# Picks in 32 of 34 scan rounds, an exact two-part bf16 run-end table, and the late product's weights prepared in mid-scan

### Which function is being tuned?

```python
h = batch_norm(x @ w1.T + b1, g1, bt1)
m = jax.ops.segment_max(h[src] - h[dst], dst, num_segments=N)
hg = jax.nn.gelu(batch_norm(jnp.concatenate([h, m], -1) @ wg.T + bg, gg, btg))
x = x + batch_norm(hg @ w2.T + b2, g2, bt2) + x_normed
x = x + experts(layernorm(x))      # 8 experts, three layers each, weighted by a softmax
```

### Which lines change?

- Picks serve rounds 1 to 32 (made in rounds 0 to 31), so 128 steps instead of 120 are picked and eight gathers fewer are issued.
- The run-end table is held as two bf16 parts (low 7 bits, the rest) whose sum is exact; a look is four bf16 matmuls instead of two in fp32. The looks start two rounds later. Three more integer and copy operations make the parts ahead of the scan.
- The late product's weights are loaded into the experts' split buffers from round 17 on, subtracted in four pieces in rounds 18 to 21, and split in rounds 22 and 23; the bias product is made in round 18.
- Buffers move: the product's columns no longer share space with its weights.

```diff
-PK = PG - 2
+PK = PG
...
-FIRSTG, BLOCKG = NG, 4
+FIRSTG, BLOCKG = 3 * NG, 4
+EARLY = 2 * NE + 1
+PIECEW = 256
...
+                def table(t, mask):
+
+                    dve.tensor_scalar(dig[:], dst_i[:], mask, None, ALU.bitwise_and)
+                    dve.drain()
+                    dve.tensor_copy(t[:, :, 0:Q], dig[:].rearrange("p (b n) -> p b n", n=Q))
                     dve.drain()
...
+                    elif c == 2:
+                        bounds()
+                    elif c == 3:
+                        table(tabl, P - 1)
+                    elif c == 4:
+                        table(tabh, FAR + 1 - P)
...
-            for i in range(PG):
+            for i in range(ROUNDS):
                 body(i, i % 2, (i // 2, i % 2) if i < 2 * NE else None)
...
+                def late_high():
+                    act.wait_ge(s_wd, 4)
+                    for k in range(KC):
+                        r = act.activation(wah[:, k, :], war[k][:], ACT.Copy, scale=dv("a1", k))
+                    r.then_inc(s_wah, 1)
...
+                    if i == EARLY + 5:
+                        late_high()
...
                 result(PK)
-                act.wait_ge(s_xs, 32 * 2 * NE)
                 act.wait_ge(s_count, NT)
...
-                act.wait_ge(s_wa, 32)
-                act.wait_ge(s_wd, 1)
-                for k in range(KC):
-                    r = act.activation(wah[:, k, :], war[:, k, :], ACT.Copy, scale=dv("a1", k))
-                r.then_inc(s_wah, 1)
...
-                    if i == PK:
-                        sp.wait_ge(s_xs, 32 * 2 * NE)
-                        sp.wait_ge(s_acc0, PK)
-                        sp.dma_start(war[:], io["wgT"][:, 0:KC, :]).then_inc(s_wa, 16)
-                        sp.dma_start(wbq[:], io["wgT"][:, KC:2 * KC, :]).then_inc(s_wa, 16)
+                        if g == 4 and i == EARLY:
+                            sp.wait_ge(s_xs, 32 * 2 * NE)
+                            for k in range(KC):
+                                sp.dma_start(war[k][:], io["wgT"][:, k, :]).then_inc(s_wa, 16)
+                        if g == 4 and EARLY <= i < EARLY + 4:
+                            subtrahend(i - EARLY)
...
+                def late_weight(j):
+                    dve.wait_ge(s_wbq, 16 * j + 16)
+                    piece = war[j // 2][:, j % 2 * PIECEW:(j % 2 + 1) * PIECEW]
+                    dve.tensor_tensor(piece, piece, wbq[:], ALU.subtract).then_inc(s_wd, 1)
...
-                        if i == PK + 1 and g == 2:
-                            dve.wait_ge(s_bgxp, 1)
...
+                        if EARLY + 1 <= i <= EARLY + 4 and g == 3:
+                            late_weight(i - EARLY - 1)
+                        if i == EARLY + 6 and g == 3:
+                            late_low()
...
+                        if q == NG * (EARLY + 1):
+                            late_shift()
                         for b in range(2):
-                            r = pe.matmul(ps[:, b, 0:Q + 1], sel[:], tab[:, 2 * h + b, :], start=True, stop=True)
+                            pe.matmul(ps[:, b, 0:Q + 1], sel[:], tabh[:, 2 * h + b, :], start=True, stop=False)
+                            r = pe.matmul(ps[:, b, 0:Q + 1], sel[:], tabl[:, 2 * h + b, :], start=False, stop=True)
                         r.then_inc(s_win, 1)
...
```

More of the change, by code:

```diff
@@ L74 @@
 assert NCH * TPC == NT and WIN * P >= E and (P - 1) * WIN < E and 4 * Q == WIN and PG * NPE == P and SLOTS * NG == NT
-assert FIRSTG + BLOCKG * NT == NG * (PK - 1) and PK % 2 == 0 and PK >= 2 * NE
+assert (NG * (EARLY + 1) - FIRSTG) % BLOCKG == 1 and FIRSTG + BLOCKG * NT == NG * (PK - 1) and PK % 2 == 0 and PK >= 2 * NE
 class Plan:
@@ L235, in build @@
         places = sub(free0, ("zT", MAT), ("gT", 2 * MAT), ("ring", 0), ("src", WIN * 4), ("pen", WIN * 4), ("oh", SLOTS * NPE * P * 4),
-                     ("part", PW * 4 + 4096), ("part_hi", PW * 4), ("free", 0))
+                     ("acc", KC * NPE * P * 4), ("part", PW * 4), ("part_hi", PW * 4), ("free", 0))
         gT = plan.at("gT", [P, NCH, GM, CW], F32, places["gT"])
@@ L274, in build @@
                  ("nodeneg", NT * 4), ("from", NT * 4), ("upto", NT * 4), ("next", 64), ("fixi", 64), ("iof", P * 4), ("ones", P * 4))
-        tab = plan.at("tab", [P, 4, Q + 1], F32, p2["tab"])
+        tabh = plan.at("tabh", [P, 4, Q + 1], BF16, p2["tab"])
+        tabl = plan.at("tabl", [P, 4, Q + 1], BF16, p2["tab"] + 8 * (Q + 1))
         junk = plan.at("junk", [P, 2, Q], BF16, p2["junk"])
-        junk4 = plan.at("junk4", [P, 4, Q], BF16, places["part"])
-        sel = plan.at("sel", [P, P], F32, p2["sel"])
+        dig = plan.at("dig", [P, WIN], I32, places["acc"])
+        sel = plan.at("sel", [P, P], BF16, p2["sel"])
         iof = plan.at("iof", [P, P], F32, p2["iof"])
@@ L292, in build @@
         dst_i = plan.at("dst_i", [P, WIN], I32, places["oh"])
-        assert WIN * 4 <= SLOTS * NPE * P * 4 and WIN * 4 <= PW * 4 + 4096
+        assert WIN * 4 <= SLOTS * NPE * P * 4 and WIN * 4 <= KC * NPE * P * 4 + PW * 4
         rowg = plan.at("rowg", [P, C], F32, high_place(6) + 3 * KC * C * 4)
@@ L472, in penalties, with bounds @@
                     dve.drain()
-                def table():
-                    dve.tensor_copy(tab[:, :, 0:Q], dst_i[:].rearrange("p (b n) -> p b n", n=Q))
+                def bounds():
                     dve.tensor_copy(dstz, dst0)
                     dve.tensor_copy(dstn, next_i[:])
+                    dve.tensor_copy(dig[:].bitcast(F32), dst_i[:])
                     dve.drain()
                     dve.memset(dstz[0:1, :], 0.0)
-                    dve.tensor_scalar(junk4[:], tab[:, :, 0:Q], dst0, None, ALU.is_equal, ALU.add, accum_out=first_len)
+                    dve.tensor_scalar(dig[:].bitcast(F32), dig[:].bitcast(F32), dst0, None, ALU.is_equal, ALU.add, accum_out=first_len)
+                    dve.drain()
+                def table(t, mask):
+                    dve.tensor_scalar(dig[:], dst_i[:], mask, None, ALU.bitwise_and)
+                    dve.drain()
+                    dve.tensor_copy(t[:, :, 0:Q], dig[:].rearrange("p (b n) -> p b n", n=Q))
                     dve.drain()
@@ L525, in _ @@
                         penalties()
-                    elif c == 1:
-                        table()
+                    elif c == 2:
[4 more added lines that the diff above has]
+                        table(tabh, FAR + 1 - P)
             @block.tensor
@@ L571, in build @@
         part = plan.at("part", [P, PW], F32, places["part"])
+        assert places["part_hi"] == places["part"] + PW * 4 and 2 * PW * 4 >= 3 * 512 * 4
+        assert places["zT"] + STEPS * C * 4 + 512 * 4 + PIECEW * 4 <= places["gT"]
+        wah = plan.at("wah", [P, KC, 512], F32R, places["part"])
+        wa_at = (places["zT"] + STEPS * C * 4, places["part"] + KC * 512 * 4)
+        war = [plan.at(f"war{k}", [P, 512], F32, at) for k, at in enumerate(wa_at)]
+        wal = [plan.at(f"wal{k}", [P, 512], F32R, at) for k, at in enumerate(wa_at)]
+        wbq = plan.at("wbq", [P, PIECEW], F32, places["zT"] + STEPS * C * 4 + 512 * 4)
         part_hi = plan.at("part_hi", [P, PW], F32R, places["part_hi"])
@@ L575, in build @@
         wrap = plan.at("wrap", [P, P], F32, p2["ids"] + P * 4)
[L576 to L585, removed]
+        accT = plan.at("accT", [P, KC, NPE * P], F32, places["acc"])
+        zs_at = (places["oh"], p2["tab"], places["oh"] + 2 * KC * CUT * 4)
+        assert zs_at[2] + 2 * KC * CUT * 4 <= places["part"] and zs_at[1] + 2 * KC * CUT * 4 <= p2["ids"]
+        zs = [plan.at(f"zs{j}", [P, 2, KC, CUT], F32R, at) for j, at in enumerate(zs_at)]
         w = sub(places["oh"], ("tailT", KC * P * 4), ("scan", KC * P * 4), ("fix", C * 4), ("rowx", 3 * P * 4))
@@ L600, in build @@
         s_row, s_c4, s_c5, s_c6, s_c7, s_p2d = (sem(f"s_c{k}_") for k in range(6))
-        s_wa, s_wd, s_bgx, s_bgxp, s_wah, s_wal, s_A, s_aev = (sem("s2_" + k) for k in "wa wd bgx bgxp wah wal A aev".split())
+        s_wa, s_wbq, s_wd, s_bgx, s_wah, s_wal, s_A, s_aev = (sem("s2_" + k) for k in "wa wbq wd bgx wah wal A aev".split())
         s_fsd = sem("s_fsd")
@@ L771, in keep, with subtrahend @@
                         sp.dma_start(wsp[q, :, a * EW + h * PW:a * EW + (h + 1) * PW], t).then_inc(s_xs, 16)
+                def subtrahend(j):
+                    if j:
+                        sp.wait_ge(s_wd, j)
+                    sp.dma_start(wbq[:], io["wgT"][:, KC + j // 2, j % 2 * PIECEW:(j % 2 + 1) * PIECEW]).then_inc(s_wbq, 16)
                 def body(i, h, piece):
@@ L796, in _ @@
                 rounds(body)
-                for i in (PG, PG + 1):
-                    for g in range(NG):
-                        store(i, g)
                 for g in range(NG):
@@ L839, in count, with late_bias, late_low @@
                         dve.tensor_copy(cnt[:, 2, t:t + 1], ps[:, 1, Q:Q + 1]).then_inc(s_count, 1)
+                def late_bias(t):
```

(32 more changed lines are left out.)

### What did one profiled run look like?

One profiled execution on the slowest core, in us unless ns is written; L12 is line 12 of the kernel. 1 busy time (PEld: TensorE's weight loads), 2 busy tenths in 40 slices (PEclk: granted clock), 3 DMA queues, 4 the chain that ended last, 5 costly groups with the idle time before them and its releaser, 6 DMA issues. The chain is left out here.

```text
span 3618.8 us, 38106 instructions
## 1 busy us (share of the span) xinstructions
PE 2902.8 (80%) x13907; PEld 2411.8 (67%) x13907; DVE 2016.0 (56%) x3943; ACT 1888.1 (52%) x2623; POOL 1507.6 (42%) x1538
## 2 busy tenths in 40 slices
PE   6378888888788878888787773218889999999998
PEld 6266666666666666666666663217778999999998
DVE  5275555556565655565565555331885555555544
ACT  5255555555565655555565552115156566556554
POOL 1446656566656656656655657651310000000000
PEclk9599889899898988999998986558989999999999
DMA  7345555555555545555555546551122424433331
GB/s 228 88 172 194 201 181 194 183 200 204 191 182 192 199 167 182 176 166 183 173 171 170 183 165 205 200 171 34 53 89 86 135 88 136 136 116 107 115 115 63
DMA packets 165040, 560.27 MB, mean 155 GB/s; under 512 B 31318, under 2 KB 68502, under 8 KB 157684
## 3 DMA queue, kind: packets, MB, share of 16 engines
q1 hardware_dynamic: 87204, 354.70, 26.7%
q0 software_dynamic: 77648, 203.13, 19.6%
HBM read 320.71 MB, written 237.00 MB: 154 GB/s over the span
## 5 line engine op out<-in xcount | busy, mean ns | idle before, releaser
L644 POOL DMA_INDIRECT ring<-runs,src_i x1444 | 1422.7, 985 | 975.6 <-DVE ring L814 493.7
L1037 PE MATMUL ps<-oh,zhl 128*128 128x512 f32 x2940 | 1261.6, 429 | 372.4 <-ACT oh L671 275.0
L1039 PE MATMUL ps<-oh,zhl 128*128 128x512 f32 x2940 | 1216.3, 414 | 1.0 <-issue 1.0
L666 ACT ACTIVATE oh<-ids,nodeneg 128x512 fp32r<-128x512 f32 x840 | 596.4, 717 | 835.1 <-PE ps L1039 412.6
L1037 PEld LDWEIGHTS ps<-oh,zhl 128*128 128x128 f32 x2940 | 597.7, 203 | 566.4 <-ACT oh L671 312.6
L820 DVE TENSOR_SCALAR oh<-ps,nodef 128x512 fp32r<-128x512 f32 x630 | 471.1, 748 | 789.7 <-PE ps L1039 422.5
L814 DVE SCALAR_TENSOR_TENSOR ring<-ring,pen 128x256 f32<-128x256 f32 x1564 | 753.6, 482 | 139.7 <-DMA ring<-runs,src_i 68.2
L1039 PEld LDWEIGHTS ps<-oh,zhl 128*128 128x128 f32 x2940 | 597.8, 203 | 136.0 <-issue 1.8
L671 ACT ACTIVATE oh<-oh,ones 128x512 fp32r<-128x512 f32 x840 | 574.5, 707 | 0.0
L1603 ACT ACTIVATE av<-ps,vecs 128x896 f32<-128x896 f32 x224 | 246.2, 1099 | 330.1 <-PE ps L193 330.0
L1751 DVE TENSOR_TENSOR h2l<-av,h2h 128x896 fp32r<-128x896 f32 x112 | 122.2, 1092 | 203.6 <-ACT h2h L1605 203.6
(11 more groups left out here) (294 smaller groups left out, 3588.7 us busy)
## 6 DMA issues: line engine op xcount, KB each, us to landing
runs<-ring SPq DMA_DIRECT2D x136, 896.0 KB
fw<-wsp SPq DMA_DIRECT2D x56, 1536.0 KB, 6.5
runs<-ring SPq DMA_DIRECT2D x102, 768.0 KB
ring<-runs,src_i POOLq DMA_INDIRECT x1444
ids<-srcT_d SPq DMA_DIRECT2D x30, 256.0 KB
res_d<-x_all SPq DMA_DIRECT2D x7, 896.0 KB
y<-res_d SPq DMA_DIRECT2D x7, 896.0 KB, 7.3
part<-in_Wx SPq DMA_DIRECT2D x16, 384.0 KB
```

Source lines behind the costliest of these rows:

```text
L644: pool.indirect_dma_start(ring[:, k, :], None, runs[0:N, :], bass.IndirectOffsetOnAxis(ap=src_i[:, STEPS * i + k:STEPS * i + k + 1], axis= ...
L666: act.activation(oh[:, v, :], ids[:, bass.ds(h, 1), :].rearrange("p a n -> p (a n)"), ACT.Abs, bias=nodeneg[:, bass.ds(SLOTS * g + v, 1)]) ...
L1037: pe.matmul(ps[:, two + k, :], z_hi(g)[:, v, cols], oh[:, v, :], start=g == 0 and v == 0, stop=False, skip_group_check=True)
L1039: r = pe.matmul(ps[:, two + k, :], z_lo(g)[:, v, cols], oh[:, v, :], start=False, stop=False, skip_group_check=True)
```

### What were the times without the change?

| | |
|---|---|
| time, median of 3 | 3611.86 us (3610.73 to 3614.86) |
| profiled execution: time, span | 3620.59 us, 3618.8 us |
| PE, DVE, ACT, POOL busy | 80%, 56%, 52%, 42% |
| gathers `ring<-runs,src_i` | 1444, mean 985 ns |
| looks `ps<-tab,sel` | 98, in 392 matmul records |
| running maxima `ring<-ring,pen` | 1564, mean 482 ns |

### What did the forecast say?

No single engine was taken to fill the scan; PE and the gathers wait for each other. Terms -34 + 17 - 5 + 9 = -13 us gave 3599 us, range 3558 to 3636 us.

### Faster or slower?

Change in run time: +0.36%.

The changed kernel took 3631.59 us (median of 23 runs, 3616.58 to 3640.93), the kernel before 3619.18 us on the same chips (23 runs, 3597.12 to 3634.28). The ratio is 1.0036, with a 95% interval of 1.0022 to 1.005: slower by 0.36%, some 13 us. The profiled execution had a span of 3639.8 us, against 3618.8 us, so it shows 21 us where the medians show 12.

What follows compares the result with a forecast made beforehand.

Steps and rivals of the forecast that it cites:

- 34 us back from shorter table looks: Scan: each of 98 looks frees 0.6 us of PE, about 59 us if PE alone paced; 34 us counted.
- 12 us lost by two more rounds with picks: Scan end: rounds 30 and 31 go from 54 + 59 us to 2 x 65, +17 us; round 32 gives -5 us.
- about 9 us lost by a late product that starts later: Late product: perhaps one piece of fourteen done by the scan's end instead of two or more, +6 to +12 us.
- The reading of ScalarE's waits: Ahead of the scan's end: ACT does one short operation per 16 us, whatever is ready, so early weights gain little.
- the half of it that was credited to the end time: Scan rounds: PE and gathers wait for each other, so a little over half of 59 us, 34 us, reaches the end.
- The forecast's own way to the other side: Scan: gathers and coupling pace rounds, cheaper looks become waiting, costs stay, 3632 us; slower by over 0.2% given 0.27.

### Why was the prediction wrong, and where it held?

The forecast was 3599 us, faster; the change made the kernel 0.36% slower (3631.59 us against 3619.18 us, interval 0.22 to 0.50%). Its sum had three terms: 34 us back from shorter table looks, 12 us lost by two more rounds with picks, about 9 us lost by a late product that starts later.

**The main cause is the two added pick rounds.** With the bf16 table and the early weights kept, but picks in 30 rounds as before, the kernel took 3606.73 us beside 3604.86 us for the kernel before (ratio 1.0003, 0.9988 to 1.0017); with picks in 32 rounds the ratio is 1.0036 (1.0022 to 1.005, on chips of its own). A round in which picks are made takes 68 us. Without them it needs four gathers more, some 5 us at 1.25 us each, but then takes mostly 57 to 60 us. So the picks of a round save four gathers and cost more than they save. By the first gather of each round, rounds 30 and 31 took 68.0 and 67.8 us with picks and 59.7 and 59.3 us without, and the round behind them became 1.2 us shorter: 15.6 us lost. From the 29th round's picks to the last gather it was 281.2 us against 268.7 us: 12.5 us. The forecast had 12 us, from windows of the trace that gave 54 and 59 us for the rounds without picks and 65 us for those with them; the first and the last of these were short, by 3 to 6 us, and the errors nearly cancel.

**The late product lost about what was forecast.** Behind the last gather it took 103.7 us with 32 pick rounds and 96.8 us with 30, which is 6.9 us where the forecast said 6 to 12 us. Against the kernel before, with 88.6 us, it is 15.1 us. Both are differences of single profiles, and with the scan's 12.5 us or more they come to more than the some 12 us between the medians, so the sizes of the two losses are not settled to better than some 6 us each. The reading of ScalarE's waits held in the main: behind the last picks it makes one step in 16 to 22 us while gathers stream, though the first four in the kernel with 30 pick rounds followed each other within 2.5 to 8 us. With the gathers of the last two rounds left out the same six steps took 9.4 us instead of 79.8 us. That is also why the early weights bring nothing. They move the first result copy of the product from 2312.6 to 2259.3 us, and the last one from 2497.2 to 2499.8 us: ready weights do not help an engine that is not let go on, and two pick rounds more then take away the stretch in which it could have done 1.75 of 14 pieces (seven of 56 copies were done by the last gather before, none after).

Is it the loading of code that holds ScalarE? DMA queues by kind, of the kernel after, from 2340 to 2430 us (packets, MB, share):

```profile
q0 software_dynamic: 3274, 8.92, 34.3%
q1 hardware_dynamic: 1872, 11.27, 32.1%
q14 instruction: 1, 0.01, 0.0%
```

ScalarE stands still four times for 18 to 21 us within them, with one packet of code in 90 us. The Trainium skill, "Runtime: NRT & Kernel Launch", section "Instruction fetch mechanics", says that code comes in blocks of 256 instructions, fetched ahead; by that, a step or two cannot need a block each, and the trace agrees.

**The step that failed is the gain of the shorter looks.** The look itself became cheaper, by 0.42 us (0.68 us instead of 1.10 us) where the forecast took 0.6 us: 98 looks are 41 us of TensorE's time, not 59 us. The failure is the half of it that was credited to the end time, on the ground that PE and the gathers wait for each other. With the table alone changed the ratio was 1.0012 (0.9993 to 1.003), with rounds of 67.6 us; in the whole change 27 rounds took the same 1836 us, with 42 us less of PE busy and 42 us more of PE idle. In place of 34 us the runs showed nothing: PE's busy share was no share in the pace. Three kernels with parts left out show what is:

- Half of the pick matmuls taken out, some 22 us of PE work a round, brought the round only to 63.3 us, about 3 us less than estimated for that chip.
- Twelve of 42 gathers taken out, with all of PE's work kept, brought it from 67.6 us to 52.2 us, and there PE was busy for 94%.
- Half the bytes of each gather brought 66.1 us, no change.

So the number of gathers moves the round and TensorE's work hardly does. The times of a round, in us; the waits and busy times are those of 300 to 1700 us of each trace, times the round, divided by 1400 us:

| kernel | round | issue of its gathers | GpSimd's wait for the chain | ScalarE "remote" | VectorE "remote" | PE busy |
|---|---|---|---|---|---|---|
| changed | 68.0 | 52.7 | 15.4 | 12.6 | 10.8 | 54.0 |
| 12 gathers fewer | 52.2 | 37.7 | 14.3 | 1.5 | 1.8 | 49.3 |
| half the pick matmuls | 63.3 | 52.7 | 10.1 | 17.3 | 14.6 | 36.3 |
| half the bytes | 66.1 | 52.7 | 13.2 | 11.3 | 8.2 | 53.3 |

The issue of the gathers, 1.255 us each, and GpSimd's waits for VectorE's chain add up to the round within 0.5 us in all four. With twelve gathers fewer the fall of 15 us is the issue time of twelve gathers, while the wait for the chain stays. ScalarE and VectorE have waits in which, as far as the view tells, the work that they wait for was done some time before ("remote"). These go with the gathers, and they were longer where PE had half its pick matmuls to do: PE's idle time grew by 13 us a round there, and these waits by 5 and 4 us. That they make the chain late, and by that the round long, is not shown: with twelve gathers fewer they vanish and GpSimd's wait for the chain stays, and with half the pick matmuls they grow and it shrinks. For the small saving of the looks they do not show it either: ScalarE's in 1400 us are 233 us before and 260 us after, but 218 us with the table alone. The forecast had seen such waits in the last rounds and did not ask for them in the rounds before.

The forecast's own way to the other side, cheaper looks that turn into waiting with both costs left, is what happened. That it was given at 3632 us and 3631.59 us were measured is in part luck: it put the loss at some 20 us on the 3611.86 us of the kernel before, and the loss is 12.4 us on 3619.18 us.

What stays open is what holds ScalarE and VectorE. It goes with the stream of gathers and their number, not their bytes and not the loading of code. The stores alone do not do it: with the last gathers left out and the stores kept, ScalarE's steps were 0.9 to 2.3 us apart. Whether it is GpSimd's making of the descriptors, their row pieces in the queues, or the stores together with them was not settled. It is open too why the wait for the chain is 10 to 15 us a round in all four kernels.

### What carries over to other kernels?

A busy share of 80% does not say that an engine paces a loop: measure the loop's length by a mark that comes once a round, and split the round of each engine into work and waits. Waits that the view ascribes to no engine's work ("remote", "issue" of many us) can take up time that another engine is relieved of, so a saving on that engine need not reach the end. Before moving gathers to TensorE, compare the length of a round with and without; here four gathers saved were worth 5 us, and the rounds that saved them were 8 to 9 us longer as they were (68 us against 59 us).

### What did the runs show of the hardware?

- With gathers of 128 rows issued at 1.25 us each, ScalarE's steps in the last rounds were mostly 16 to 22 us apart, though each took 1 us and its operands had been made long before; with the gathers left out and the stores kept they were 0.9 to 2.3 us apart. Some steps beside gathers came after 2 to 8 us, and why is open.
- With twelve gathers of 42 left out a round was 15.4 us shorter, 1.3 us a gather, which is their issue time; a round was as long at 512 as at 1024 bytes a row (66.1 us, against an estimated 66 us).
- One 128x392 look in fp32 took 1.10 us, as four bf16 matmuls 0.68 us, 0.17 us for each, at a granted clock of 1.00.
- TensorE's granted clock, a mean of stretches at 2.4 and at 1.2 GHz, was lower the more PE idled: 0.98 where it was busy for 94%, 0.91 before (82%), 0.89 with shorter looks (79%), 0.75 with half the picks' matmuls (57%).
